# Attention scores from two fp32r parts, two heads stacked in the rows

## Chip, cores and metric
The kernel runs on one core of a Trainium2 chip. The metric is the device time of one execution in microseconds (us). Before the change it is 1395.34 us, the median of 3 runs (1394.68 to 1395.82).

## The reference, cut to what matters
Two layers on x of shape (4, 1024, 256). The change touches only the causal attention of the first: 16 heads of 16 channels on the layer-normed x.

```python
q = einsum('bld,dhe->blhe', x, Wq); k = einsum(... Wk); v = einsum(... Wv)
a = einsum('bqhd,bkhd->bhqk', q, k) / Dh ** 0.5
a = softmax(where(tril, a, -inf), axis=-1)
o = einsum('bhqk,bkhd->bqhd', a, v)
out = einsum('blhe,hed->bld', o, Wout)
```
The rest is a router with top-2 of 8 experts and a capacity of 1280 rows, their gated layers, then a second layer with a linear recurrence and a gated layer of quantised weights. All is computed to float32 accuracy.

## The kernel before
Work goes through four blocks, one after the other: projection (`build_project`), attention (`build_attend`), experts and finish. Each engine has its own written-out program; semaphores order them.

**Projection.** The rows of x are normalised, turned and split into two fp32r parts. Then a loop over 8 chunks of 512 rows, each of 4 steps `m` (two halves of query, two of key): TensorE makes one bank of 128x512 by 6 fp32r matmuls (`query_key`) and in steps 0 to 2 some values rows (2, 1 and 1 tiles of 6 matmuls); ScalarE writes the first bf16 part (L444), VectorE the rest of it in float32 (L589), ScalarE copies that to the second bf16 part (L436), GpSimd subtracts for the third (L319). GpSimd also writes the low parts of the next chunk's x (L310, two a chunk). SP stores the three parts to DRAM (`qk_parts`, 384 KB a step). Between these, VectorE and TensorE run a bisection for the router, one trial a step: VectorE L594, L596, L598, L572, L574, L578, then a count on TensorE (L375), which the next trial needs.

**Attention.** A unit is a quad of 4 heads of one batch row; there are 16. The product of query and key is taken as six products of bf16 parts (`TERMS`), laid out in the rows of one matmul: 6 x 16 = 96 rows (`STACK`), with 3 more for the row maxima (query side: minus the maximum in three bf16 parts, key side: ones). `load_term` loads each stack of 16 rows, 12 DMAs of 128 KB per unit. Row tiles (L873, `row_tile`) make scores of 128 queries against up to 512 keys, from which VectorE takes the row maximum (L989 with the causal mask where the tile has the diagonal, L993 without). Turned tiles (L918, in `scoreT`) make the scores again with keys in the partitions, 99 rows, so that the maximum is subtracted in the product; ScalarE applies exp (L964), GpSimd cuts the diagonal (L839), and values matmuls (L899, float32, four heads in four column groups) add into `outps`.

The order is a list of 12 slots a unit (`STEPS`): in slot s TensorE issues 4 turned tiles of this unit, after each of them one row tile of a later unit (`tiles_beside`), and after the third head the values of slot s-2 (`LAG`). Turned tiles are 512, 384, 256, 128, four times 512, then 512, 384, 256, 128 columns wide. The 48 row tiles of a unit (`TILES`) run head by head, each head over the 12 pairs of `HALVES`, so that every slot has 1536 columns of them. Three banks for each kind (`NSCORE`, `NTURNED`) are the slack between the engines. When the maxima of the next unit are complete, VectorE splits them in 6 steps (`split_max`), TensorE turns them (L879), ScalarE copies (L948) and SP writes them with 3 DMAs into the query stack (L775, `max_rows`); the next unit's first slot waits for them. SP loads the stacks of the unit after next plus one in slot 2.

Of the kernel before, what the change touches and what calls it, by code (L numbers as in the profile page):

```python
# [37 lines left out]
PARTS = 3  # L38
# [9 lines left out]
TERMS = [(0, 0), (0, 1), (1, 0), (1, 1), (0, 2), (2, 0)]  # L48
# [31 lines left out]
def build_constants(nc, ctx, g):  # L80
# [5 lines left out]
    g.identb = sb("identb", [P, P], BF16)  # L86
    filled = ctx.enter_context(nc.semaphore("filled"))
    cut = ctx.enter_context(nc.semaphore("cut"))
    with nc.Block() as block:
        @block.gpsimd  # L90
        def _(pool):
            nc.gpsimd.memset(g.ident[:, :], 0.0).then_inc(filled, 1)
            nc.gpsimd.memset(g.identb[:, :], 0.0).then_inc(filled, 1)
            pool.wait_ge(filled, 2)
            for t in (g.ident, g.identb):
                nc.gpsimd.affine_select(out=t[:, :], in_=t[:, :], compare_op=ALU.not_equal, fill=1.0,
                                        base=0, pattern=[[-1, P]], channel_multiplier=1).then_inc(cut, 1)
            pool.wait_ge(cut, 2)
# [13 lines left out]
def build_project(nc, g, x, Wq, Wk, Wv, router_w):  # L112
# [6 lines left out]
    with ExitStack() as ctx:  # L119
# [31 lines left out]
        rest = two("rest", [P, CHUNK])  # L151
        parts = two("parts", [P, MC, PARTS, CHUNK], BF16)
# [56 lines left out]
        rest_done = sem("rest_done")  # L209
        mid_done = sem("mid_done")  # L210
# [41 lines left out]
        with nc.Block() as block:  # L252
            @block.sync
            def _(sp):
# [17 lines left out]
                for i in range(0, B):  # L272
                    for s in range(2):
                        n = i * 2 + s
                        for m in range(MC):
                            sp.wait_ge(lo_done, PRIME + n * MC + m + 1)
                            sp.dma_start(g.qk_parts[m // KC, :, (m % KC) * P:(m % KC + 1) * P, chunk(i, s)].rearrange(
                                "r p t -> p r t"), parts[s][:, m, :, :]).then_inc(stored[s], 16)
# [10 lines left out]
            def _(pool):  # L289
# [37 lines left out]
            def _(pe):  # L327
# [33 lines left out]
                def query_key(n, s, m):  # L361
                    pe.wait_ge(rest_done, PRIME + n * MC + m - 1)
# [31 lines left out]
                pe.wait_ge(rest_done, PRIME + 2 * B * MC)  # L394
# [7 lines left out]
            def _(act):  # L402
# [31 lines left out]
                def mid(n, s, m):  # L434
                    act.wait_ge(rest_done, PRIME + n * MC + m + 1)
                    nc.scalar.copy(parts[s][:, m, 1, :], rest[m % 2][:, :]).then_inc(mid_done, 1)  # L436

                def body(i, s, more):
# [12 lines left out]
                    mid(n, s, MC - 1)  # L451
# [7 lines left out]
            def _(dve):  # L459
# [120 lines left out]
                def body(i, s, more):  # L580
# [4 lines left out]
                    for m in range(MC):  # L585
                        done = 2 + (n * MC + m) * TRIALSTEPS
                        dve.wait_ge(hi_done, PRIME + n * MC + m + 1)
                        dve.wait_ge(lo_done, PRIME + n * MC + m - 1)
                        nc.vector.scalar_tensor_tensor(out=rest[m % 2][:, :], in0=qk[m % 2][:, :],  # L589
                                                       scalar=DH ** -0.5 if m < KC else 1.0,  # L590
                                                       in1=parts[s][:, m, 0, :], op0=ALU.mult,
                                                       op1=ALU.subtract).then_inc(rest_done, 1)
# [51 lines left out]
HALVES = [(3, 0), (0, 0), (7, 0), (6, 1), (4, 0), (1, 0), (5, 0), (5, 1), (7, 1), (2, 0), (6, 0), (4, 1)]  # L644
TILES = [(h, qt, half) for h in range(4) for qt, half in HALVES]
# [34 lines left out]
def build_attend(nc, g, wg, wu):  # L680
# [3 lines left out]
    with ExitStack() as ctx:  # L684
# [12 lines left out]
        qst = [sb(f"qst{q}", [STACK + MAXROWS, 4, L], BF16) for q in range(QUADS)]  # L697
        kst = [sb(f"kst{q}", [STACK + MAXROWS, 4, L], BF16) for q in range(QUADS)]
# [3 lines left out]
        maxrest = sb("maxrest", [P, 4, QT], F32)  # L702
        maxparts = sb("maxparts", [P, MAXROWS, 4, QT], BF16)
        maxturned = sb("maxturned", [MAXROWS * 4 * QT, P], BF16)
# [57 lines left out]
        with nc.Block() as block:  # L762
# [182 lines left out]
            def _(act):  # L945
# [28 lines left out]

                for n in range(len(TERMS)):
                    load_term(act, 0, 0, 1, n)
# [992 lines left out]
```

## Time and profile before

| | us |
|---|---|
| median of 3 runs | 1395.34 |
| the profiled execution | 1390.35 |
| its span, first to last instruction | 1388.6 |
| TensorE busy | 1249.5 |
| VectorE busy | 1006.1 |
| ScalarE busy | 701.1 |
| GpSimd busy | 338.7 |

The time is that of one execution; the span is what its trace covers. Busy times are sums over the whole span, in which the four blocks differ. A matmul's length in the trace contains its latency, so the distance between two starts is what one costs in a dense row.

### The profile page before, as it was taken

Reading aid. Unit: us, or ns where it says so; the run is one execution under the profiler, and the core shown is the slowest. Engines: PE = TensorE matmul, PEld = TensorE weight load, DVE = VectorE, ACT = ScalarE, POOL = GpSimd, SP = SyncE. Lnnn points to the kernel's source line nnn. Section 1 sums busy time; section 2 is a strip of 40 time slices with the busy share of each in tenths; the row PEclk is TensorE's granted clock in tenths of the full one; section 3 lists DMA queues with packets and bytes.
Section 4 is the critical chain, followed back from the end, with each engine's and each line's share of the span. In section 5 each row is a group of like instructions: output and inputs, shape, how many; then the busy total and the mean of one; then the engine's idle time right before and its main releaser. Section 6 shows DMA issues by size and latency. Waiting matters only on the chain. (4 is left out here: it accounts for less than half of the span.)

```text
span 1388.6 us, 23173 instructions
## 1 busy us (share of the span) xinstructions
PE 1249.5 (90%) x8203; PEld 885.3 (64%) x8203; DVE 1006.1 (72%) x2607; ACT 701.1 (50%) x1462; POOL 338.7 (24%) x378
## 2 busy tenths in 40 slices
PE   6777547999999999999789999999978789999997
PEld 6666412333333333333289999999967778888887
DVE  7799967999999999988045564555633478888873
ACT  3355302777777777787644454455523433333332
POOL 1066471112111122277400000000030444444110
PEclk9999855999999999999989999999989899999999
DMA  8067798354566446621133123331220712222100
GB/s 299 2 154 177 162 157 166 51 79 63 75 85 87 67 63 84 84 66 52 56 141 129 50 92 118 130 129 39 103 99 32 219 31 62 69 69 70 37 16 31
DMA packets 119443, 128.28 MB, mean 92 GB/s; under 512 B 45140, under 2 KB 96022, under 8 KB 119328
## 3 DMA queue, kind: packets, MB, share of 16 engines
q1 hardware_dynamic: 112704, 112.37, 35.6%
q0 software_dynamic: 6144, 13.65, 3.6%
q10 hardware_dynamic: 480, 0.79, 0.4%
q8 instruction: 65, 1.06, 0.3%
q14 instruction: 50, 0.41, 0.1%
HBM read 85.08 MB, written 44.43 MB: 93 GB/s over the span
## 5 line engine op out<-in xcount | busy, mean ns | idle before, releaser
L964 ACT ACTIVATE probs<-scoreT 128x512 f32<-128x512 f32 (+3 forms) x768 | 329.1, 496 | 127.4 <-PE scoreT L918 122.0
L873 PE MATMUL score<-kst,qst 96*128 96x512 bf16 (+3 forms) x768 | 253.1, 345 | 28.8 <-DMA vst<-v_rows 22.7
L989 DVE CUSTOM_DVE_ANT_0 score<-score,queue 128x512 f32<-128x512 f32 (+3 forms) x512 | 245.4, 506 | 42.1 <-PE score L873 36.4
L918 PE MATMUL scoreT<-qst,kst 99*128 99x512 bf16 (+3 forms) x768 | 240.6, 333 | 10.1 <-issue 6.0
L918 PEld LDWEIGHTS scoreT<-qst,kst 99*128 99x128 bf16 x768 | 74.7, 99 | 189.8 <-ACT probs L964 135.1
L993 DVE TENSOR_REDUCE rowmax<-score 128x1 f32<-128x512 f32 x256 | 175.6, 686 | 6.8 <-PE score L873 6.7
L899 PE MATMUL outps<-probs,vst 128*17 128x512 f32 (+3 forms) x1536 | 161.9, 493 | 2.4 <-POOL probs L839 1.7
L839 POOL TENSOR_SCALAR_AFFINE_SELECT probs<-probs 128x512 f32<-128x512 f32 x128 | 81.9, 640 | 330.7 <-ACT probs L964 330.6
L873 PEld LDWEIGHTS score<-kst,qst 96*128 96x128 bf16 x768 | 76.1, 99 | 92.0 <-DMA vst<-v_rows 23.1
L1300 ACT CAST hhi<-hidden 128x320 fp32r<-128x320 f32 x128 | 59.0, 461 | 125.4 <-DVE hidden L1355 125.4
L1359 DVE TENSOR_TENSOR hlo<-hidden,hhi 128x320 fp32r<-128x320 f32 x128 | 65.1, 509 | 77.8 <-ACT hhi L1300 77.8
L1355 DVE TENSOR_TENSOR hidden<-act_out,ups 128x320 f32<-128x320 f32 x128 | 62.3, 487 | 62.7 <-ACT act_out L1296 40.3
L1206 POOL TENSOR_SCALAR fresh<-fresh 128x1536 f32<-128x1536 int32 x2 | 8.2, 4096 | 327.6 <-DMA fresh<-in_L_attn_Wout 327.6
L1725 ACT CAST fhhi<-fhidden 128x512 fp32r<-128x512 f32 x48 | 29.8, 621 | 86.3 <-DVE fhidden L1857 86.3
L989 DVE DVE_READ_ACCUMULATOR2_ANT rowmax<- 128x1 f32 x512 | 72.7, 142 | 0.0
L107 PE MATMUL yps<-split,fhhi 128*128 128x256 f32 x224 | 65.0, 290 | 6.8 <-DVE fhlo L1780 4.6
L1569 POOL DMA_INDIRECT answer<-answers,index x64 | 63.4, 991 | 23.5 <-issue 17.1
L819 POOL DMA_INDIRECT queues<-xn_all,slots x64 | 63.1, 986 | 15.5 <-issue 14.1
L899 PEld LDWEIGHTS outps<-probs,vst 128*17 128x17 f32 x1536 | 25.8, 95 | 62.8 <-ACT probs L964 45.8
L108 PE MATMUL yps<-split,fhlo 128*128 128x256 f32 x224 | 64.3, 287 | 0.0
L109 PE MATMUL yps<-split,fhhi 128*128 128x256 f32 x224 | 64.2, 287 | 0.0
L1296 ACT ACTIVATE act_out<-gps 128x320 f32<-128x320 f32 x128 | 55.5, 433 | 5.4 <-PE gps L109 5.4
(287 smaller groups left out, 3226.8 us busy)
## 6 DMA issues: line engine op xcount, KB each, us to landing
qk_parts<-parts SPq DMA_DIRECT2D x32, 384.0 KB, 2.7
qst<-qk_parts SPq DMA_DIRECT2D x96, 128.0 KB, 7.4
kst<-qk_parts SPq DMA_DIRECT2D x90, 128.0 KB, 7.9
fresh<-in_L_ffn_wg SPq DMA_DIRECT2D x8, 1024.0 KB, 7.1
fresh<-in_L_ffn_wu SPq DMA_DIRECT2D x8, 1024.0 KB, 9.1
raw<-in_L_ffn_wd SPq DMA_DIRECT2D x8, 1024.0 KB, 11.3
queues<-zeros SPq DMA_DIRECT2D x10, 512.0 KB, 7.1
queue<-queues SPq DMA_DIRECT2D x8, 640.0 KB, 5.1
```

The source lines that it names most:

```text
L107: nc.tensor.matmul(out, left[0], right[0], start=first, stop=False)
L108: nc.tensor.matmul(out, left[1], right[0], start=False, stop=False)
L109: return nc.tensor.matmul(out, left[0], right[1], start=False, stop=last)
L839: nc.gpsimd.affine_select(out=tile, in_=tile, compare_op=ALU.is_ge, fill=0.0, base=0, pattern=[[0, 4], [1, P]], channel_multiplier=-1).the ...
L873: nc.tensor.matmul(bank[:, 0:width], qst[q][0:STACK, h, qt * P:(qt + 1) * P], kst[q][0:STACK, h, k0:k0 + width], start=True, stop=True).th ...
L899: mm = nc.tensor.matmul(outps[32 * h:32 * h + VW, off:BANK], vst[q][:, j, h * VW:(h + 1) * VW], probs[s % 3][:, h, off:BANK], start=j == 0 ...
L918: nc.tensor.matmul(scoreT[m % NTURNED][:, off:BANK], kst[q][:, h, j * P:(j + 1) * P], qst[q][:, h, qc * BANK + off:(qc + 1) * BANK], start ...
L964: nc.scalar.activation(probs[s % 3][:, h, off:BANK], scoreT[m % NTURNED][:, off:BANK], ACT.Exp).then_inc(exp_done, 1)
L989: nc.vector.tensor_tensor_reduce(out=bank, in0=bank, in1=causal[:, BANK - width:BANK], scale=1.0, scalar=-3e38, op0=ALU.add, op1=ALU.max, ...
L993: nc.vector.tensor_reduce(top, bank, AX.X, ALU.max).then_inc(max_done, 1)
L1359: nc.vector.tensor_tensor(hlo[:, f, cols], hidden[n % 2][:, :], hhi[:, f, cols].bitcast(F32), ALU.subtract).then_inc(hlo_done, 1)
L1569: nc.gpsimd.indirect_dma_start(answer[k][s][:, t, :], None, g.answers, bass.IndirectOffsetOnAxis(ap=index[s][:, k, t:t + 1], axis=0)).then ...
```

## The change
Query and key are split into two fp32r parts instead of three bf16 ones, and three products are taken instead of six. A stack is then 48 rows (50 with the two parts of the maximum), and two heads stand in the rows of one tile: heads 0 and 2 from partition 0, heads 1 and 3 from partition 64. In the projection ScalarE writes the high part and VectorE the low part directly; the buffer `rest`, ScalarE's second copy and GpSimd's subtraction go. `load_term` issues two DMAs for each of six terms (12 of 128 KB as before, rows of 4 KB instead of 2). The maximum is split in 3 steps and written by 4 DMAs. The rows of ones are filled by 16 small DMAs of ScalarE's queue instead of memsets. The order of heads is 0, 1, 3, 2 for both kinds of tile, the row tiles of a slot are now the same (qt, half) of all four heads, and turned tiles of 128 columns are widened to 256.

```diff
-PARTS = 3
+PARTS = 2
-TERMS = [(0, 0), (0, 1), (1, 0), (1, 1), (0, 2), (2, 0)]
+TERMS = [(0, 0), (0, 1), (1, 0)]
...
-        rest = two("rest", [P, CHUNK])
-        parts = two("parts", [P, MC, PARTS, CHUNK], BF16)
+        parts = two("parts", [P, MC, PARTS, CHUNK], F32R)
...
-                    for m in range(MC):
-                        if 1 <= m <= KC and more:
-                            low_rows(n + 1, i + s, 1 - s, m - 1)
-                        pool.wait_ge(mid_done, PRIME + n * MC + m + 1)
-                        nc.gpsimd.tensor_tensor(parts[s][:, m, 2, :], rest[m % 2][:, :], parts[s][:, m, 1, :],
-                                                ALU.subtract).then_inc(lo_done, 1)
+                    if more:
+                        for c in range(KC):
+                            low_rows(n + 1, i + s, 1 - s, c)
...
-                        if m:
-                            mid(n, s, m - 1)
...
-                        dve.wait_ge(lo_done, PRIME + n * MC + m - 1)
-                        nc.vector.scalar_tensor_tensor(out=rest[m % 2][:, :], in0=qk[m % 2][:, :],
+                        nc.vector.scalar_tensor_tensor(out=parts[s][:, m, 1, :], in0=qk[m % 2][:, :],
...
-HALVES = [(3, 0), (0, 0), (7, 0), (6, 1), (4, 0), (1, 0), (5, 0), (5, 1), (7, 1), (2, 0), (6, 0), (4, 1)]
-TILES = [(h, qt, half) for h in range(4) for qt, half in HALVES]
+HALVES = [(3, 0), (2, 0), (1, 0), (0, 0), (7, 1), (6, 1), (5, 1), (4, 1), (4, 0), (5, 0), (6, 0), (7, 0)]
+TURNED_HEADS = (0, 1, 3, 2)
+ROW_HEADS = (0, 1, 3, 2)
+TILES = [(h, qt, half) for qt, half in HALVES for h in ROW_HEADS]
+NARROW = 2 * P
+GROUP = 64
+PAIRS = 2
...
-        qst = [sb(f"qst{q}", [STACK + MAXROWS, 4, L], BF16) for q in range(QUADS)]
-        kst = [sb(f"kst{q}", [STACK + MAXROWS, 4, L], BF16) for q in range(QUADS)]
+        qst = [sb(f"qst{q}", [P, PAIRS, L], F32R) for q in range(QUADS)]
+        kst = [sb(f"kst{q}", [P, PAIRS, L], F32R) for q in range(QUADS)]
...
+        def rows_of(h, count):
+            return slice(GROUP * (h % 2), GROUP * (h % 2) + count), h // 2
...
-            eng.dma_start(st[q][n * DH:(n + 1) * DH, :, :],
-                          g.qk_parts[side, part, 4 * DH * q:4 * DH * (q + 1), bass.ds(i * L, L)].rearrange(
-                              "(h d) t -> d h t", d=DH)).then_inc(stack_in[q], 16)
+            for a in range(2):
+                eng.dma_start(st[q][GROUP * a + n * DH:GROUP * a + (n + 1) * DH, :, :].bitcast(F32),
+                              g.qk_parts[side, part, 4 * DH * q:4 * DH * (q + 1), bass.ds(i * L, L)].rearrange(
+                                  "(h a d) t -> a d h t", a=2, d=DH)[a]).then_inc(stack_in[q], 16)
...
-                    nc.tensor.matmul(bank[:, 0:width], qst[q][0:STACK, h, qt * P:(qt + 1) * P],
-                                     kst[q][0:STACK, h, k0:k0 + width], start=True, stop=True).then_inc(score_done, 1)
+                    wide = width
+                    part, pair = rows_of(h, STACK)
+                    nc.tensor.matmul(bank[:, 0:wide], qst[q][part, pair, qt * P:(qt + 1) * P],
+                                     kst[q][part, pair, k0:k0 + wide], start=True, stop=True).then_inc(score_done, 1)
...
-                            nc.tensor.matmul(scoreT[m % NTURNED][:, off:BANK], kst[q][:, h, j * P:(j + 1) * P],
-                                             qst[q][:, h, qc * BANK + off:(qc + 1) * BANK],
+                            low = min(off, BANK - NARROW)
+                            part, pair = rows_of(h, STACK + MAXROWS)
+                            nc.tensor.matmul(scoreT[m % NTURNED][:, low:BANK], kst[q][part, pair, j * P:(j + 1) * P],
+                                             qst[q][part, pair, qc * BANK + low:(qc + 1) * BANK],
```

## Rows read from the trace of the kernel before

**Rows 1.** The page, part 1: busy us (share of the span) xinstructions of each engine.
```profile
PE 1249.5 (90%) x8203; PEld 885.3 (64%) x8203; DVE 1006.1 (72%) x2607; ACT 701.1 (50%) x1462; POOL 338.7 (24%) x378
```

**Rows 2.** Stretches: us, busy PE, PEld, DVE, ACT, POOL, PEclk, DMA share, GB/s.
```profile
66.00:160.00 94.00, 75.01 (x409) 60.85 (x409) 87.00 (x218) 47.66 (x76) 54.89 (x44) 1.00 0.72 163
...
191.00:217.00 26.00, 21.47 (x50) 5.15 (x51) 24.59 (x86) 0.00 (x0) 14.80 (x16) 0.50 1.07 199
217.00:231.00 14.00, 7.19 (x18) 1.72 (x17) 7.92 (x27) 0.26 (x1) 0.00 (x0) 0.50 1.08 180
231.00:685.00 454.00, 444.08 (x3109) 157.45 (x3107) 390.63 (x1325) 341.54 (x814) 133.40 (x177) 0.99 0.47 72
```

**Rows 3.** Groups by line, 74 to 155 us: busy us, mean ns, idle before.
```profile
L319 POOL TENSOR_TENSOR parts<-rest,parts 128x512 bf16<-128x512 f32 x28 | 35.1, 1252 | 31.7 <-ACT parts L436 31.7
...
L310 POOL TENSOR_TENSOR split<-turned_all,split 128x512 fp32r<-128x512 f32 x13 | 16.8, 1292 | 0.0
...
L596 DVE TENSOR_SCALAR bit<-bit 128x8 int32<-128x8 int32 x27 | 16.0, 594 | 0.0
...
L572 DVE TENSOR_TENSOR trial<-limit,bit 128x8 int32<-128x8 int32 x27 | 10.4, 385 | 0.9
...
L598 DVE TENSOR_TENSOR limit<-limit,grow 128x8 int32<-128x8 int32 x27 | 5.4, 199 | 0.0
```

**Rows 4.** Order of time, VectorE, projection: start us, us, instruction.
```profile
104.02 0.69 DVE L589 SCALAR_TENSOR_TENSOR rest<-qk,parts 128x512 f32<-128x512 f32 x1 [0.16 <-ACT parts L444]
...
106.26 0.69 DVE L589 SCALAR_TENSOR_TENSOR rest<-qk,parts 128x512 f32<-128x512 f32 x1
```

**Rows 5.** Order of time, TensorE, start of the attention.
```profile
191.16 1.14 PE L873 MATMUL score<-kst,qst 96*128 96x512 bf16 x3 [22.66 <-DMA vst<-v_rows]
...
216.80 0.34 PE L879 MATMUL small<-identb,maxparts 128*96 128x128 bf16 x1 [2.34 <-DVE maxparts L1020]
...
230.78 0.59 PE L918 MATMUL scoreT<-qst,kst 99*128 99x512 bf16 x1 [6.03 <-issue]
```

**Rows 6.** DMA: packets of 264 to 282 us; GB/s in 40 slices of 219 to 236 us.
```profile
DMA packets 2162, 2.15 MB, mean 119 GB/s; under 512 B 1264, under 2 KB 1264, under 8 KB 2160
...
GB/s 169 159 121 140 169 178 111 135 169 164 135 140 169 164 135 155 151 176 139 106 145 169 306 297 165 251 405 405 443 386 405 424 395 414 405 337 106 0 0 0
```

**Rows 7.** Order of time, TensorE, one steady unit.
```profile
353.62 0.84 PE L899 MATMUL outps<-probs,vst 128*17 128x384 f32 x8
...
355.01 0.38 PE L918 MATMUL scoreT<-qst,kst 99*128 99x512 bf16 x1
355.23 0.38 PE L873 MATMUL score<-kst,qst 96*128 96x512 bf16 x1
...
363.24 1.05 PE L899 MATMUL outps<-probs,vst 128*17 128x512 f32 x8
364.22 0.39 PE L918 MATMUL scoreT<-qst,kst 99*128 99x512 bf16 x1
...
382.12 0.84 PE L899 MATMUL outps<-probs,vst 128*17 128x384 f32 x8
```

**Rows 8.** Order of time, fp32r matmuls and a weight load in dense stretches.
```profile
102.23 0.39 PE L109 MATMUL qk<-split 128*128 128x512 f32 x1
...
102.46 0.39 PE L107 MATMUL qk<-split 128*128 128x512 f32 x1
102.46 0.19 PEld L108 LDWEIGHTS qk<-split 128*128 128x128 f32 x1
...
1000.06 0.28 PE L107 MATMUL dps<-split,hhi 128*128 128x256 f32 x1
1000.18 0.28 PE L108 MATMUL dps<-split,hlo 128*128 128x256 f32 x1
```

**Rows 9.** Order of time, VectorE, row tiles of the first unit.
```profile
198.70 0.69 DVE L993 TENSOR_REDUCE rowmax<-score 128x1 f32<-128x512 f32 x1
...
199.30 0.56 DVE L989 CUSTOM_DVE_ANT_0 score<-score,queue 128x384 f32<-128x384 f32 x1
```

More of the change, by code:

```diff
@@ L92, in _ @@
             nc.gpsimd.memset(g.ident[:, :], 0.0).then_inc(filled, 1)
[L93 to L98, printed above, removed]
+            pool.wait_ge(filled, 1)
+            nc.gpsimd.affine_select(out=g.ident[:, :], in_=g.ident[:, :], compare_op=ALU.not_equal, fill=1.0,
+                                    base=0, pattern=[[-1, P]], channel_multiplier=1).then_inc(cut, 1)
+            pool.wait_ge(cut, 1)
 BITS = 30
@@ L711, in build_attend @@
         small = psum("small", [P, TPC, P])
[L712 removed]
+        turned_max = small[0:MAXROWS * 4 * QT, 0, :]
         sent = ctx.enter_context(nc.semaphore("sent"))
@@ L719, in build_attend @@
         causal = g.queue[:, 0:BANK // D, :].rearrange("p t d -> p (t d)")
+        ones = g.queue[0:PAIRS * L // P, BANK // D, 0:P]
         expert_in = [ctx.enter_context(nc.semaphore(f"expert_in{m}")) for m in range(2)]
@@ L774, in max_rows @@
                     for r in range(MAXROWS):
-                        sp.dma_start(qst[q][STACK + r:STACK + r + 1, :, :].rearrange("o h t -> o (h t)"),
-                                     maxturned[r * 4 * QT:(r + 1) * 4 * QT, :]).then_inc(max_in[q], 16)
+                        for a in range(2):
+                            row, first = GROUP * a + STACK + r, (2 * r + a) * PAIRS * QT
+                            sp.dma_start(qst[q][row:row + 1, :, :].rearrange("o h t -> o (h t)").bitcast(F32),
+                                         maxturned[first:first + PAIRS * QT, :].bitcast(F32)).then_inc(max_in[q], 16)
                 def slot(i, k):
@@ L854, in _ @@
                 pool.wait_ge(mask_cut, PRIME + 1)
-                for q in range(QUADS // 2, QUADS):
-                    nc.gpsimd.memset(kst[q][STACK:STACK + MAXROWS, :, :], 1.0).then_inc(ones_set, 1)
+                nc.gpsimd.memset(ones, 1.0).then_inc(ones_set, 1)
                 for n in range(EARLY):
@@ L960, in slot @@
                         act.wait_ge(pv_done, PRIME + u * NS + s - 2)
-                        for h in range(4):
-                            m = 4 * s + h
+                        for n, h in enumerate(TURNED_HEADS):
+                            m = 4 * s + n
                             act.wait_ge(scoreT_done, PRIME + u * 4 * NS + m + 1)
@@ L965, in slot @@
                                                  ACT.Exp).then_inc(exp_done, 1)
-                            if s == TURN_MAX and h == 1 and exists(i, unit + 1):
-                                act.wait_ge(max_in[unit % QUADS], PRIME + 16 * MAXROWS * (row + 1))
+                            if s == TURN_MAX and n == 1 and exists(i, unit + 1):
+                                act.wait_ge(max_in[unit % QUADS], PRIME + 32 * MAXROWS * (row + 1))
                                 copy_max(u + 1)
@@ L976, in _ @@
                     load_term(act, 0, 0, 1, n)
+                act.wait_ge(ones_set, PRIME + 2)
+                for q in range(QUADS):
+                    for a in range(2):
+                        for r in range(MAXROWS):
+                            row = GROUP * a + STACK + r
+                            act.dma_start(kst[q][row:row + 1, :, :].rearrange("o h t -> o (h t)").bitcast(F32), ones).then_inc(ones_in, 16)
                 copy_max(0)
@@ L985, in row_tile @@
                     width = min(BANK, (qt + 1) * P - half * BANK)
-                    top, bank = rowmax[unit % 2][:, half, h, qt:qt + 1], score[t % NSCORE][:, 0:width]
+                    place = (h % 2) * PAIRS + h // 2
+                    top, bank = rowmax[unit % 2][:, half, place, qt:qt + 1], score[t % NSCORE][:, 0:width]
                     if half * BANK + width == (qt + 1) * P:
```

67 lines of the change are left out of this document (25 added, 42 removed).

## The prediction
> **What bounds the kernel now.** I read the page's busy line first, then the table of stretches, then the order of time inside three stretches. The busy line says TensorE 90%, VectorE 72% [rows 1], but over stages that differ. The stretches that the change touches are 66 to 160 us (projection), 191 to 231 us (first unit) and 231 to 685 us (attention) [rows 2]; all behind 691 us is the same code. In the projection VectorE is the fullest (87.0 of 94 us), in the attention TensorE (444 of 454 us, VectorE 391), at full clock (0.99). From 191 to 231 us the DMA share is above 1.0 and TensorE's clock 0.50.
>
> A unit is one quad of heads of one batch row: 12 slots, each with 4 turned score matmuls (T), 4 row tiles (R) and one group of values matmuls (V). V groups of the same slot stand at 353.62 and 382.12 us [rows 7]: 28.5 us a unit. A 512-column score matmul is followed by the next 0.22 us later, that is 0.43 ns a column or one column a cycle at 2.4 GHz; a 512-column V blocks TensorE for 0.98 us (363.24 to 364.22) [rows 7]. A unit has 96 score matmuls of 384 columns in the mean: 36,864 x 0.43 ns = 15.8 us. Its V groups (six of 512 columns, two each of 384, 256 and 128) are 4608 columns x 1.91 ns = 8.8 us. The other 3.9 us are transposes, changes between score and V matmuls, and waits. So a unit is TensorE's work nearly end to end, with VectorE at 391/454 x 28.5 = 24.5 us close behind.
>
> **The projection.** ScalarE's second copy and GpSimd's subtraction (L319) go, VectorE writes the low part itself; its instruction count per step stays. What GpSimd's work costs VectorE is seen in two tiny instructions of 128x8: L596 takes 594 ns and L572 385 ns in the mean, their like L598 199 ns [rows 3]. Over 32 steps that is 32 x (0.395 + 0.186) = 18.6 us of blocking, on the chain that sets the step (the bisection's count goes VectorE, TensorE, VectorE). GpSimd's tensor work there is 32 x 1.25 (L319) + 16 x 1.29 (L310) = 61 us; L310's 21 us stay, and its two instructions now stand back to back. With two thirds of the blocking gone: -12 us of the 94. Check: an undisturbed step is 2.24 us (104.02 to 106.26) [rows 4] against 94/32 = 2.94 in the mean; 32 x 0.70 = 22 us is the most that could go, but in the step with eight values rows (12 matmuls of 256 columns beside 6 of 512) TensorE alone needs 12 x 0.12 + 6 x 0.23 = 2.8 us [rows 8], so some stays. A second floor is new: the stores grow from 384 to 512 KB each, 32 x 0.13 MB = +4.2 MB. The stretch moved 163 GB/s x 94 us = 15.3 MB at a share of 0.72, that is 226 GB/s if full; 19.5 MB need 86 us. I take -8 us (the DMA floor), ends -3 (half the blocking moves to L310's pair) and -16 (wider rows of 2 KB cost less per byte, and all of L319's blocking goes).
>
> The Trainium skill, page "SBUF — State Buffer", section "Who interferes with whom", says that a VectorE instruction in a two-port mode and a GpSimd instruction exclude each other for a whole instruction. By that rule the trace agrees: L596 and L572 are stretched while TENSOR_TENSOR runs on POOL. It would also have L310's pair block up to 2 x 1.29 us per chunk, the -3 end.
>
> **The first unit.** Four heads' stacks are loaded from 174.6 us on; the first row tile starts at 191.16 us, its wait 22.66 us on a DMA; 48 row tiles run at VectorE's pace; the row maxima are transposed at 216.80 us; the first T starts at 230.78 us, 14 us later [rows 5]. In those 14 us the row-maximum DMAs stand behind the loads. So the DMA backlog sets this end, not the tiles. Bytes and counts of the loads stay (12 of 128 KB and one of 272 KB per quad), but each now writes 16 partitions x 2 rows of 4 KB instead of 4 of 2 KB, and successive ones alternate between partitions below and above 64. In steady state such loads run at a mean of 119 GB/s, with the packets of the other kind in it; once the weights (128 partitions, 4 KB) are alone in the queue the rate goes to 405 GB/s [rows 6]. So the 16 rows limit, not the memory. If alternation lifts the rate to 150 GB/s, the quad arrives at 187 us, the tiles end at 213 and T starts at about 217: -14 us. If not, 0. I take -5, nearer the row of today. Fewer splitting steps for the maximum (3 instead of 6), the memsets that go and the 16 small DMAs that fill the rows of ones all lie inside the same wait; if the backlog went, the three steps would give 0.6 us, and 16 DMAs on ScalarE's queue would still have 30 us.
>
> The skill's same page, section "Door 1: The DMA port swizzle", says a transfer to 16 partitions reaches four of 16 ports, at about 104 GB/s, and that partitions 64 up use other ports; but also that two transfers at once hardly gain (+6%). The row's 119 GB/s agrees with the first half. By its first half alone this is rival 1 below, by its second it is 0.
>
> **The attention, per unit.**
> (a) Type: fp32r matmuls of 512 columns follow each other in 0.23 us (102.23 to 102.46), of 256 in 0.12 (1000.06 to 1000.18) [rows 8], bf16 ones in 0.22: +0.01 us x 96 = +1.0 us.
> (b) T of 128 columns are widened to 256: 8 x 0.06 = +0.5 us.
> (c) R of 128 columns stay (8 a unit), now in fp32r. No row shows this type below 256 columns. Below: by columns, 0. Above: V, fp32 proper, takes 1.91 ns a column, so 0.25 instead of 0.06 us: 8 x 0.19 = +1.5. I take +1.1: both types read four bytes an element, and a row of it being as cheap at 256 says little of 128.
> (d) Overlap: in the order T0 R0 T1 R1 T3 R3 V T2 R2, with heads 0 and 2 in partitions 0 up and heads 1 and 3 in 64 up, matmuls in turn change halves only at R0 to T1 (V stands in the other place). T1 and R0 have the same width in every slot now, as the tiles of a slot are one (qt, half): 512 in six slots, 384, 256 and 128/256 in two each. Gain at most 6 x 0.21 + 2 x (0.16 + 0.11 + 0.05) = 1.9 us. Nothing excludes 0. I take -1.9.
> (e) Weights: an fp32r weight load is 190 ns long, hidden in dense stretches (0.12 us spacing). Where a T waits for an exp, its load starts after the wait; +0.08 us at some of 48: 0 to +1.0, I take +0.2.
> (f) Balance. Before, the row tiles of every slot are 1536 columns; now 2048, 1536, 1024 or 512, in the slots where T is as wide. VectorE takes 0.60 us for a 512-column reduction (198.70 to 199.30) [rows 9]. A slot of four 512s is 2.4 us of it plus the normalisation in slots 4 and 8. TensorE in such a slot: 8 x 0.23 - 0.21 + V. With V of 256 and 128 columns (slots 4, 5) and 0.1 for the change to V that is 2.2 and 2.0 us: VectorE is late by 0.2 + 0.4 us and the normalisation. With V of 512 (slots 6 to 8) it is 2.7 us, TensorE again. Three score banks let VectorE lag by two tiles (1.2 us), so most is absorbed. Against this, in the narrow slots TensorE waits today for VectorE at 512-wide tiles, about 1.2 of the 28.5 us (what is left of the 3.9 after transposes and changes, an estimate); with narrow tiles there that goes. I take -0.5 (0.7 of waits left); ends -1.1 and +1.6 (every slot costs the larger of the two engines).
> Sum: 1.0 + 0.5 + 1.1 - 1.9 + 0.2 - 0.5 = +0.4 us. Units with row tiles beside them: 14 (the last two have none or a third, so (a), (b) there are in ScalarE's shade): +5.6 us. Ends: -1.6 x 14 = -22 (c, e at 0, f at -1.1), and +2.9 x 14 = +41 (c +1.5, e +1.0, f +0.8, overlap kept).
> The fourth row-maximum DMA (4 x 0.6 us of issue instead of 3) has three slots, 6.3 us, before the next unit; if late, up to 1 us per unit.
>
> The skill's page "TensorE: Matmul & The Clock Gate", section "Part 3: Packing small matmuls — row/col tiling", says that a weight load overlaps a running matmul only when their row groups differ. By it, six of eight score matmuls here would show their weight load, some 0.1 us each, over 100 us in all. The rows speak against it: dense fp32r matmuls on the same 128 rows stand 0.12 us apart while a load is 190 ns long.
>
> **Sum.** -8 - 5 + 5.6 = -7.4 us on the profiled 1390.35 us (span 1388.6): 1383. The three timed runs have their median 5.0 us above that execution, so 1388 for the median.
>
> **Rivals.**
> 1. The loads do reach both halves and the narrow R cost by columns: first unit -14, attention +0.4 - 1.1 = -0.7 x 14 = -10, projection -8: -32 us, 1363. For: 405 GB/s in the row. Against: adjacent transfers must really overlap. Chance 0.15.
> 2. VectorE becomes the bound of a unit. Place: slots 4, 5, 8 and 0, price (f) at +1.6 instead of -0.5, +2.1 x 14 = +29 us, total +22: 1417; at half of that lag +7: 1403. It decides once VectorE is late by more than two tiles, 1.2 us, at the end of slot 5. For: 0.6 us plus a normalisation is close to it. Against: slots 6 and 7 give 0.3 and 0.7 us back. Chance 0.18.
> 3. R0 and T1 don't overlap (each waits for the other's end, or T1's semaphore from ScalarE comes late): (d) at 0, +1.9 x 14 = +27, total +19: 1414. Nothing in the trace shows two of this kind beside each other, though V's four heads do so in columns. Chance 0.12.
> 4. The clock falls to 1.2 GHz in attention, as it is from 191 to 231 us where TensorE is 21.5 of 26 us busy at VectorE's pace. Every fall of 10 us costs about 5. Against: 0.99 over 454 us, and the work per slot is as dense. Chance 0.04.
> 5. The parts cancel to within 0.2%: 0.11.
> Forecast: 0.40.
>
> **Range and chances.** 0.2% (2.8 us) is about what can be told from no change. Faster: forecast 0.38, rival 1 0.15, the mildest end of 2 0.01: 0.54. Same: rival 5 0.11 and the forecast's upper end 0.02: 0.13. Slower: 2 to 4, 0.17 + 0.12 + 0.04 = 0.33. The range 1360 to 1414 takes in rivals 1 and half of 2 and 3; the likeliest case alone is 1376 to 1391.
>
> **What would show it.** Projection: L596 near 0.3 us in the mean, the stretch near 86 us, ending at 152. First unit: from loads' start to the first T 51 us (56 now), and the median landing of the loads below 16.9 us. Attention: V to V 28.9 us a unit; T1 starting within 0.03 us of R0; narrow R to the next T 0.2 us; waits for rowmax in slots 5 and 0. Wrong would be: a unit under 28 or over 30 us, or a projection that keeps its 94.

## The result, and the profile after

The changed kernel took 1681.05 us (median; 1662.53 to 1706.62), the kernel before 1395.17 us: a ratio of 1.195, interval 1.1891 to 1.2008. It is slower by 286 us, far outside the range of 1360 to 1414. The profiled execution of it took 1690.12 us, 9 us above the median.

The page of the changed kernel: busy us by engine, and the granted clock in 40 slices.
```profile
PE 1564.5 (93%) x8203; PEld 1097.2 (65%) x8203; DVE 1011.5 (60%) x2557; ACT 698.0 (41%) x1430; POOL 291.2 (17%) x343
...
PEclk7698556555555555555555579999999879999999
```

Against [rows 1], VectorE and ScalarE did the same work (1011.5 and 698.0 us, before 1006.1 and 701.1). TensorE has the same 8203 matmuls but 1564.5 us of them instead of 1249.5. The granted clock says why: from the start of the attention to its end the digits stand at 5, once at 6. The same in stretches (columns as in [rows 2]):

```profile
66.00:160.00 94.00, 74.95 (x412) 61.47 (x410) 84.32 (x226) 33.22 (x46) 17.74 (x14) 0.97 0.88 221
300.00:400.00 100.00, 100.00 (x406) 48.52 (x405) 56.16 (x175) 45.26 (x105) 10.18 (x16) 0.50 0.29 44
600.00:700.00 100.00, 100.00 (x408) 48.77 (x408) 55.90 (x175) 45.00 (x103) 10.18 (x16) 0.50 0.29 44
```

In the attention TensorE is busy for 100.00 of 100 us at a granted clock of 0.50 (1.2 GHz), where before it stood at 0.99 [rows 2]. VectorE has fallen to 56 of 100 us: it is far from being the bound. The costliest groups of TensorE from 300 to 900 us (line, shape, count, busy us, mean ns) show the same:

```profile
L916 PE MATMUL scoreT<-qst,kst 50*128 50x512 f32 x288 | 159.4, 751 | 0.0
L870 PE MATMUL score<-kst,qst 48*128 48x512 f32 x288 | 145.3, 643 | 0.0
L895 PE MATMUL outps<-probs,vst 128*17 128x512 f32 x592 | 141.1, 1046 | 0.0
```

The values matmul (L895) isn't touched by the change, and it is slow too. Its group of eight blocked TensorE for 0.98 us [rows 7]; here, order of time, TensorE of the changed kernel, it blocks it for 1.84 (499.04 to 500.88), and a 256-column score matmul is followed by the next after 0.21 us (501.69 to 501.90) where 0.12 is the pace at 2.4 GHz [rows 8]:

```profile
499.04 1.91 PE L895 MATMUL outps<-probs,vst 128*17 128x512 f32 x8
500.88 0.69 PE L916 MATMUL scoreT<-qst,kst 50*128 50x384 f32 x2
...
501.69 0.41 PE L916 MATMUL scoreT<-qst,kst 50*128 50x256 f32 x1
501.90 0.41 PE L870 MATMUL score<-kst,qst 48*128 48x256 f32 x1
```

The length of a unit is read from ScalarE's copy of the turned row maxima, one a unit (changed kernel first, then before):

```profile
350.16 0.25 ACT L947 CAST maxturned<-small 64x128 fp32r<-64x128 f32 x1
...
399.63 0.25 ACT L947 CAST maxturned<-small 64x128 fp32r<-64x128 f32 x1
```
```profile
397.44 0.25 ACT L948 COPY maxturned<-small 96x128 bf16<-96x128 bf16 x1
...
425.95 0.25 ACT L948 COPY maxturned<-small 96x128 bf16<-96x128 bf16 x1
```

That is 49.47 us a unit against 28.51. From the first such copy to the last there are 15 units: 727.7 us (214.51 to 942.23) against 441.6 (217.18 to 658.82), so 286 of the 300 us by which the profiled execution is longer than the one before come from here. Another 16 us stand behind the last copy, most of them in the last unit, which also runs at 0.50. What lies ahead gave 8.7 us (the first T at 222.11 us, before 230.78 [rows 5]).

Three things changed at once for a score matmul: its type, the number of rows that it uses (48 or 50, before 96 and 99), and its order, in which one pair a slot (R0 and T1) stands in different halves of the rows. Theory A: the rows of the array that are at work, counted over time, set the granted clock; two matmuls beside each other in the two halves count together. Rival B: the fp32r type does it. Rival C: the new order of tiles (its waits, or its uneven slots) does it.

### The profile page after: what moved, and what is told of

It is laid out like the page before. It is cut to its first block and busy times, and to the rows that moved or that the text cites. A ratio compares the mean times of both kernels' runs of the same rounds, so it can differ in the third digit from the quotient of the medians.

```text
span 1688.4 us, 23055 instructions
## 1 busy us (share of the span) xinstructions
PE 1564.5 (93%) x8203; PEld 1097.2 (65%) x8203; DVE 1011.5 (60%) x2557; ACT 698.0 (41%) x1430; POOL 291.2 (17%) x343
## 5 line engine op out<-in xcount | busy, mean ns | idle before, releaser
L963 ACT ACTIVATE probs<-scoreT 128x512 f32<-128x512 f32 (+3 forms) x768 | 340.8, 493 | 415.9 <-PE scoreT L916 409.0
L995 DVE CUSTOM_DVE_ANT_0 score<-score,queue 128x256 f32<-128x256 f32 (+3 forms) x512 | 241.6, 513 | 219.3 <-PE score L870 217.1
L916 PE MATMUL scoreT<-qst,kst 50*128 50x512 f32 (+2 forms) x768 | 362.6, 647 | 3.7 <-ACT probs L963 3.7
L916 PEld LDWEIGHTS scoreT<-qst,kst 50*128 50x128 f32 x768 | 178.2, 291 | 281.7 <-issue 198.2
L870 PE MATMUL score<-kst,qst 48*128 48x512 f32 (+3 forms) x768 | 338.2, 555 | 24.6 <-DMA vst<-v_rows 23.6
L895 PE MATMUL outps<-probs,vst 128*17 128x512 f32 (+3 forms) x1536 | 277.4, 814 | 0.7 <-POOL probs L835 0.7
L870 PEld LDWEIGHTS score<-kst,qst 48*128 48x128 f32 x768 | 199.6, 311 | 69.7 <-DMA vst<-v_rows 24.0
L999 DVE TENSOR_REDUCE rowmax<-score 128x1 f32<-128x512 f32 x256 | 164.3, 685 | 93.2 <-PE score L870 93.2
L895 PEld LDWEIGHTS outps<-probs,vst 128*17 128x17 f32 x1536 | 29.2, 109 | 74.4 <-ACT probs L963 66.3
```

Of the source, the lines that this page charges most:

```text
L870: nc.tensor.matmul(bank[:, 0:wide], qst[q][part, pair, qt * P:(qt + 1) * P], kst[q][part, pair, k0:k0 + wide], start=True, stop=True).then ...
L895: mm = nc.tensor.matmul(outps[32 * h:32 * h + VW, off:BANK], vst[q][:, j, h * VW:(h + 1) * VW], probs[s % 3][:, h, off:BANK], start=j == 0 ...
L916: nc.tensor.matmul(scoreT[m % NTURNED][:, low:BANK], kst[q][part, pair, j * P:(j + 1) * P], qst[q][part, pair, qc * BANK + low:(qc + 1) * ...
L963: nc.scalar.activation(probs[s % 3][:, h, off:BANK], scoreT[m % NTURNED][:, off:BANK], ACT.Exp).then_inc(exp_done, 1)
L995: nc.vector.tensor_tensor_reduce(out=bank, in0=bank, in1=causal[:, BANK - width:BANK], scale=1.0, scalar=-3e38, op0=ALU.add, op1=ALU.max, ...
L999: nc.vector.tensor_reduce(top, bank, AX.X, ALU.max).then_inc(max_done, 1)
```

## The experiments

**Fewer rows alone.** The kernel before in all else: bf16, its own order, no pairs. Both score matmuls use 48 rows (the other products of parts, and the row maximum, are left out).

```
-  qst[q][0:STACK, h, ...], kst[q][0:STACK, h, ...]        # row tiles, 96 rows
+  qst[q][0:48, h, ...], kst[q][0:48, h, ...]
-  kst[q][:, h, ...], qst[q][:, h, ...]                    # turned, 99 rows
+  kst[q][0:48, h, ...], qst[q][0:48, h, ...]
```

> The kernel before, with both score matmuls (row tiles and turned tiles) on rows 0 to 47 of the stacks instead of 96 and 99; type, columns, order, loads and all else as before. It leaves out three of the six products and the row maximum. Theory A (the clock of the attention follows how many rows of the array work): the granted clock of the attention falls from 0.99 to about 0.5 and the time goes to 1600 to 1700 us. Rival B (the type fp32r with its longer weight loads keeps the clock down): clock 0.99, time 1395 within 10 us. Rival C (the order, with narrow slots and overlapped pairs, does it): as B.

Measured: 1646.97 us, 1.1803 (1.1769 to 1.1838). Stretches of it:

```profile
400.00:500.00 100.00, 100.00 (x390) 28.36 (x389) 57.43 (x175) 46.20 (x98) 9.53 (x15) 0.50 0.30 39
500.00:600.00 100.00, 99.38 (x616) 32.22 (x614) 82.36 (x277) 66.72 (x158) 15.87 (x25) 0.87 0.49 68
```

One edit, less work in the array, and the loss is there, in time and clock as theory A had it: 51.65 us a unit at 0.50. From 526 to 608 us the clock was granted in full by itself, and the units there took 28.89 us: the same instructions at either level. So neither B nor C is needed.

**Half of the score matmuls with 48 rows** (row tiles alone; they leave out the other products).

> The kernel before, with only the row tiles on 48 rows; turned tiles keep 99. It leaves out three of the six products in the scores from which the maximum is taken. Theory A: half of the score work at half the rows; if the clock has a threshold between, it is 1.0 or 0.5 for most of the attention, otherwise it alternates; time between 1395 and 1650. Rivals B and C: clock 0.99 and 1395 within 10 us.

Measured: 1664.05 us (1635.67 to 1692.43), the clock going to and fro (0.77, 0.63, 0.85, 0.66 in the four stretches of 100 us from 300 us). Its time doesn't measure the clock alone, as another cost came in. At full clock a unit of it takes 35.93 us, where 48 rows in both took 28.89. Matmuls of 48 and of 99 rows follow each other here by 0.32 us, where two of 99 and 96 rows do by 0.22 [rows 7]:

```profile
341.83 0.39 PE L918 MATMUL scoreT<-qst,kst 99*128 99x512 bf16 x1
342.15 0.39 PE L873 MATMUL score<-kst,qst 48*128 48x512 bf16 x1
342.47 0.39 PE L918 MATMUL scoreT<-qst,kst 99*128 99x512 bf16 x1
```

The 0.10 us more is as long as the weight load between them (98 ns): it is no longer hidden where the height changes.

**A dose.** The same edit with 64 and with 80 rows.

> As e1, but 64 rows instead of 48. It leaves out two of the six products and the row maximum. If rows in use count one by one, the clock is up for longer than in e1 (82 + 44 us of it) and the time between 1395 and 1600; if only halves of the array count, as e1: 1647 within 40 us.

> As e1, but 80 rows, which reach into the other half of the array. It leaves out one of the six products and the row maximum. If halves count: clock 0.99, 1395 within 10 us. If rows count one by one with the limit between 80 and 96: lower clock for a part, 1400 to 1600.

| rows of a score matmul (bf16) | time, us | granted clock in the attention |
|---|---|---|
| 48 | 1646.97 | mostly 0.50 |
| 64 | 1440.56 (1423.11 to 1458.02) | 1.0 for 362 us, 0.50 in the last 116 (in the execution of 1458.02 us) |
| 80 | 1400.43, ratio 1.0055 (1.0021 to 1.0089) | 1.0 for 427 us |
| 96 and 99 (before) | 1395.17 | 0.99 over 454 us |

The stretches from 450 to 500 us of the three kernels, 48 rows, 64 rows, 80 rows:

```profile
450.00:500.00 50.00, 50.00 (x197) 13.97 (x190) 28.24 (x86) 22.36 (x47) 4.45 (x7) 0.50 0.31 38
```
```profile
450.00:500.00 50.00, 49.51 (x352) 17.05 (x350) 45.86 (x157) 37.94 (x89) 8.24 (x13) 1.00 0.64 84
```
```profile
450.00:500.00 50.00, 49.53 (x354) 17.79 (x351) 46.11 (x160) 37.16 (x89) 8.25 (x13) 1.00 0.63 81
```

TensorE is busy for 50.00, 49.51 and 49.53 of 50 us. A busy share near 100% does not tell which clock is granted; the rows do. And 64 rows are not as 48, though both lie in one half: it isn't the halves that count. With the rows, what stands in them changes too (the smaller parts are the ones left out), and no run takes the two apart.

**All 128 rows in fp32r.** The changed kernel with both heads' rows in each score matmul and the padding rows zero (scores of two heads are summed, the row maximum isn't subtracted). No pair can run side by side now.

```
-  return slice(GROUP * (h % 2), GROUP * (h % 2) + count), h // 2
+  return slice(0, P), h // 2
```

> The changed kernel with every score matmul over all 128 rows of the stacks (both heads at once, the unused rows zero, cleared ahead of the loads, which adds some 10 to 20 us at the start; the rows of ones are zero, so no maximum is subtracted). It leaves out the separation of the two heads. Type, column counts, order and number of matmuls as in the changed kernel; no two run beside each other. Theory A (rows at work set the clock): clock near 1.0 in the attention and a unit of 29 to 31 us, time 1400 to 1430. Theory B (type) and C (order, narrow slots): clock 0.50, unit 51 us, time above 1700.

Measured: 1460.69 us, 1.0482 (1.0461 to 1.0503). The clock is back:

```profile
400.00:500.00 100.00, 100.00 (x629) 57.80 (x628) 83.58 (x269) 67.68 (x160) 15.28 (x24) 1.00 0.44 67
```

B falls, since the type is the change's, and C too, since the order is. Theory A had the clock right and the times too low: the unit is 31.83 us, not 29 to 31, and the whole 1460.69, not 1400 to 1430. Of the 65 us over the kernel before, 29 stand ahead of the copy of the first unit's maxima (246.63 us, before 217.18), as the loads wait for the zeroing.

**More pairs.** The changed kernel has one pair in a slot, two of its eight score matmuls. These two have three pairs and four.

```
-  TURNED_HEADS = (0, 1, 3, 2);  ROW_HEADS = (0, 1, 3, 2)
+  TURNED_HEADS = (0, 1, 2, 3);  ROW_HEADS = (0, 1, 2, 3)      # three pairs
+  TURNED_HEADS = (0, 2, 1, 3);  ROW_HEADS = (1, 3, 0, 2)      # four pairs
```

> The changed kernel with the heads in the order 0, 1, 2, 3 for both kinds of tile: three changes between the halves without values matmuls between them, where the changed kernel has one. Theory A (rows at work): overlapped pairs have both halves on, so the clock is at 1.0 for a larger part of the attention than in the changed kernel (0.50), and the time falls below 1681 by 40 us or more. Rival B (type): clock stays at 0.50; only the overlap itself gives, 2 x 0.32 us (a 384-column matmul at 1.2 GHz) x 12 x 14 = 108 us at most. Rival C (overlap is what lowers the clock): not faster.

> The changed kernel with turned heads in the order 0, 2, 1, 3 and row tiles in the order 1, 3, 0, 2, so that each turned tile stands beside a row tile of the other half: eight score matmuls in the time of four. Theory A: both halves work in nearly all score time, the clock is 1.0 for most of the attention; then VectorE bounds a unit at 24.5 us or more: 1340 to 1400 us. Rival B: clock 0.50, overlap gives at most 3 x 0.32 x 12 x 14 = 161 us of 1681: 1520. Rival C: 1681 or more.

Measured: 1580.46 us (1.1327, 1.1244 to 1.1410) and 1469.10 us (1.0529, 1.0498 to 1.0559), against 1681 with one. With three pairs the clock goes to and fro, units of 31.18 us at full clock and 48.43 at half; with four it is mostly full, 30.26 us a unit. Its stretches:

```profile
300.00:400.00 100.00, 96.33 (x636) 43.21 (x636) 82.01 (x279) 66.77 (x162) 16.91 (x27) 0.94 0.50 75
400.00:500.00 100.00, 96.67 (x614) 43.22 (x617) 80.38 (x264) 64.76 (x154) 15.45 (x25) 0.86 0.42 64
```

Less of TensorE's time is busy than in the changed kernel (96 against 100 us), and it has more clock. Of the 212 us between one pair and four the overlap itself gives little: at half clock a unit takes 49.47 us with one pair and 48.43 with three. The rest comes with the share of time at full clock. That two matmuls beside each other count as the rows of both is what theory A says, and these runs fit it. Its 1340 to 1400 us for four pairs missed all the same, as the clock still fell in places and a unit took 30.26 us at full clock, where 24.5 or more was expected.

**The new order of tiles alone**, in the kernel before (bf16, 96 and 99 rows):

```
-  HALVES = [(3, 0), (0, 0), (7, 0), (6, 1), ...]
-  TILES = [(h, qt, half) for h in range(4) for qt, half in HALVES]
+  HALVES = [(3, 0), (2, 0), (1, 0), (0, 0), (7, 1), ...]
+  TILES = [(h, qt, half) for qt, half in HALVES for h in range(4)]
```

> The kernel before, with only the order of the row tiles changed to that of the changed kernel (the four heads of one (qt, half) in a slot, wide with wide). My step on balance had it at -0.5 us a unit: 1395 - 7 = 1388, the rival (VectorE bound in the wide slots) at +1.6 a unit: 1418. The clock should stay at 0.99 by theory A; by theory C it would fall.

Measured: 1420.82 us, 1.0195 (1.0178 to 1.0212), at a clock of 1.0; the unit is 30.60 us, +2.1. Idle time ahead of the weight loads of four units, first the kernel before (340.43 to 454.46 us), then this one (350.04 to 472.45):

```profile
L873 PEld LDWEIGHTS score<-kst,qst 96*128 96x128 bf16 x192 | 18.7, 98 | 12.1 <-DVE rowmax L993 2.5 <-DVE rowmax L989 1.9
...
L879 PEld LDWEIGHTS small<-identb,maxparts 128*96 128x96 bf16 x4 | 0.5, 119 | 1.7 <-DVE maxparts L1020 1.7
```
```profile
L873 PEld LDWEIGHTS score<-kst,qst 96*128 96x128 bf16 x192 | 18.7, 97 | 19.0 <-DVE rowmax L989 6.3 <-DVE rowmax L993 4.1
...
L879 PEld LDWEIGHTS small<-identb,maxparts 128*96 128x96 bf16 x4 | 0.5, 119 | 5.5 <-DVE maxparts L1020 5.5
```

The row tiles' loads wait 6.9 us more and those of the maxima 3.8 more, 2.7 us a unit, mostly for VectorE: about the 2.1 that the unit lost. This is the prediction's rival 2. At its +1.6 us a unit it would cost 22 us over 14 units; the order alone cost 27 (against 1393.46 us, which the kernel before took beside it).

**Type and order taken apart.** The 128-row kernel with the old order of tiles, and that one again with nothing widened (`NARROW = P`).

> The fp32r kernel of the run with all 128 rows (both heads' rows together in every score matmul, the padding rows zero, the row maximum's rows not subtracted, so scores of two heads are summed) with the tile order of the kernel before in place of that of the change. If order and type add up, the unit falls from 31.83 us by the 2.10 us that the order alone cost in bf16, to 29.7 us, and the time from 1460.69 to about 1400 us (clock 2.4 GHz in the attention from a little after its start). If the fp32r score matmuls themselves are what VectorE waits for, the unit stays above 31 us.

> As the run before it (fp32r, all 128 rows, scores of two heads summed, the kernel before's tile order) but with no widening: score matmuls of 128 columns stay 128 columns wide. A 128-column fp32r matmul took 0.06 us in the trace of the 128-row run, as its columns say, so the eight widened ones of a unit give back 8 x 0.06 = 0.5 us: unit 29.2 us, time about 7 us under the run before it. If fp32r below 256 columns were slower (four times, as the widening supposes), a 128-column matmul would take 0.21 us and the unit would not fall at all, or rise by up to 1.3 us with 16 narrow ones of row tiles and turned.

Measured: 1450.21 us (1.0411, 1.0392 to 1.0430) and 1448.09 us (1.0396, 1.0376 to 1.0416), units of 30.91 and 30.93 us. Both expectations missed (that nothing fell without the widening was the second one's alternative, but not by slow narrow matmuls). The order costs 0.9 us a unit in fp32r (31.83 less 30.91), not the 2.1 of bf16: costs of two engines don't add. And the widening costs nothing. What remains against 28.51 is +2.4 us a unit, and it isn't waits for VectorE: those ahead of the row tiles' loads were 1.6 us in 240. It is in the weight load, here of the last of these kernels and then of the kernel before (mean ns after the comma):

```profile
L923 PEld LDWEIGHTS scoreT<-qst,kst 128*128 128x128 f32 x372 | 69.8, 188 | 68.5 <-ACT probs L970 54.8 <-issue 4.5
```
```profile
L918 PEld LDWEIGHTS scoreT<-qst,kst 99*128 99x128 bf16 x171 | 16.6, 98 | 38.3 <-ACT probs L964 27.4 <-issue 3.2
```

An fp32r load is 188 ns long, a bf16 one 98. Behind a 512-column matmul both are hidden (379.53 to 379.76 us in fp32r, 0.23); behind a values group, or behind a narrow matmul, only the short one is. In order of time, TensorE of the kernel with nothing widened:

```profile
381.23 0.50 PE L923 MATMUL scoreT<-qst,kst 128*128 128x512 f32 x1
381.56 0.28 PE L877 MATMUL score<-kst,qst 128*128 128x256 f32 x1
```
```profile
377.47 0.27 PE L877 MATMUL score<-kst,qst 128*128 128x128 f32 x1
377.59 0.33 PE L923 MATMUL scoreT<-qst,kst 128*128 128x128 f32 x1
377.75 0.45 PE L877 MATMUL score<-kst,qst 128*128 128x512 f32 x1
```

The first T behind a values group takes 0.33 us to the next matmul where bf16 has 0.22 to 0.23 there and elsewhere [rows 7]; with one in each of 12 slots that is 1.3 of the 2.4 us. Two matmuls of 128 columns in turn take 0.12 and 0.16 us, not 0.06. Added up over five units of both traces, what stands right behind a 128-column score matmul takes 0.8 us a unit more, and the other 512-column ones 0.3 (0.23 us each, before 0.22). So widening a narrow one to 256 fills time that the next load needs anyway.

The Trainium skill, page "TensorE: Matmul & The Clock Gate", section "Weight-path perf modes — Fast Weight Load (FWL) and DoubleRow", says that a full 128-column load runs faster for types other than fp32. The trace agrees: 98 against 188 ns.

**A candidate.** The changed kernel with four pairs and 1536 columns of row tiles in every slot, each head at another width, so that VectorE's work is even (`HALVES` is in another order too).

```
+  TILES = [(h,) + HALVES[(s + 3 * n) % 12] for s in range(12) for n, h in enumerate(ROW_HEADS)]
```

> The changed kernel with all heads of a unit in pairs of the two row halves (turned heads 0, 2, 1, 3; row heads 1, 3, 0, 2) and a new order of row tiles in which each slot has 1536 columns of row tiles (the four heads take different widths in one slot), in place of 2048 in some slots and 1024 in others. Theory A (the rows of the array at work set the granted clock; the tile order overloads VectorE in the wide slots): at 2.4 GHz the unit falls from 30.26 us (all pairs with the order of the change) to about 28.5 us, as before. A slot with uneven pairs overlaps less, so part of the attention may stand at 1.2 GHz; estimate 1400 us if none does and 1470 us if a quarter does. Rival (the tile order costs nothing when heads are paired; the 30.26 us come from the pairs themselves): the unit stays within 0.3 us of 30.26.

Measured: 1473.14 us (1442.99 to 1484.76), 1.0433 (1.0342 to 1.0525). At full clock its unit is 29.4 us, 0.9 less than with the change's order and within 0.9 of the kernel before. But the clock was full for less of the time:

```profile
400.00:450.00 50.00, 49.05 (x302) 21.39 (x301) 38.74 (x129) 29.66 (x75) 9.37 (x15) 0.83 0.41 61
500.00:550.00 50.00, 49.77 (x237) 20.72 (x233) 32.43 (x104) 25.80 (x61) 6.37 (x10) 0.54 0.33 52
```

Two matmuls of unequal widths run beside each other only for the shorter one's time; by theory A that is the reason, but it wasn't tried by itself. What the even slots gave, the clock took. No kernel tried here beats the one before.

**The projection.** Its gain was half of what was forecast, 3.9 of 8 us. The changed kernel with GpSimd's subtraction (L304) on a quarter of the columns from the third chunk on:

```
+  half = slice(0, CHUNK if n < 2 else CHUNK // 4)
```

> The changed kernel with GpSimd's subtraction in the projection done for a quarter of the columns from the third chunk on (the low part of x is stale in the rest, so query, key and values are off). It asks what held the projection's gain to 3.9 us where 8 were forecast. If GpSimd's back-to-back pair is what holds the chain of the bisection (two instructions of 128x8 on VectorE took 1.27 and 1.20 us behind it in place of 0.17 each), a chunk of four steps falls from 11.74 us to 10.2 (11.74 less most of 2.13, with the stores' DMA share then at 1.0 as the floor), and the first row tile stands near 179 us in place of 187.29. If the stores' DMAs are the floor already (share 0.88), the chunk stays within 0.3 us of 11.74 and the first row tile within 2 us of 187.3. The attention is untouched: the granted clock stays at 1.2 GHz there for most of its length, and the time near 1680 us less what the projection gives.

Measured: a chunk of four steps fell from 11.74 to 10.09 us, and the first row tile from 187.29 to 178.04, as the first theory there said. (The whole took 1651.12 us, 1621.05 to 1681.19 in two runs; its attention is at half clock for most of its length, and how long differs from run to run.) GpSimd and VectorE, order of time, first of the changed kernel:

```profile
105.27 2.53 POOL L304 TENSOR_TENSOR split<-turned_all,split 128x512 fp32r<-128x512 f32 x2 [9.20 <-ACT split L423]
...
105.32 1.27 DVE L581 TENSOR_TENSOR limit<-limit,grow 128x8 int32<-128x8 int32 x1
106.62 1.20 DVE L556 TENSOR_TENSOR trial<-limit,bit 128x8 int32<-128x8 int32 x1
```
```profile
102.44 0.88 POOL L305 TENSOR_TENSOR split<-turned_all,split 128x128 fp32r<-128x128 f32 x2 [9.22 <-ACT split L424]
...
102.47 0.45 DVE L582 TENSOR_TENSOR limit<-limit,grow 128x8 int32<-128x8 int32 x1
102.95 0.39 DVE L557 TENSOR_TENSOR trial<-limit,bit 128x8 int32<-128x8 int32 x1
```

2.47 us fell to 0.84: 1.63 of the 1.65 us that the chunk gained. Only now do the stores' DMAs fill the stretch, at 264 GB/s and not at the 226 that the prediction took for full:

```profile
90.00:140.00 50.00, 45.68 (x260) 37.52 (x259) 46.03 (x137) 21.73 (x30) 4.41 (x10) 1.00 1.01 264
```

## Why the prediction was wrong

**The step that failed is the clock of the attention.** The sum kept it at 0.99; rival 4 had the right mechanism, 1.2 GHz there, at a chance of 0.04. Against it stood "0.99 over 454 us, and the work per slot is as dense". The same number of columns at the same pace isn't the same work: each score matmul uses 48 to 50 of the array's rows, where it used 96 to 99. The run with 48 rows in bf16 shows that this alone is enough, the one with 128 rows in fp32r that neither type nor order nor widening does it, and those with more pairs that the overlap doesn't either. The price "every fall of 10 us costs about 5" was near: a unit that takes 31.47 us at full clock took 49.47 at half, so 10 us at half clock cost 3.6. But the fall lasted 710 us. The range left the case out, so no other term could have saved it.

The Trainium skill, page "TensorE: Matmul & The Clock Gate", Part 1, section "What's actually happening", has the clock follow how busy TensorE has been of late. Read as the busy line of a profile, that rule gives full clock here; the rows have 100.00 of 100 us busy at 0.50, and the measurement decides.

**The sum's attention term, +0.4 us a unit, was wrong as well, which the clock hides.** The changed kernel itself has no steady unit at full clock, but the run with the smaller subtraction has one, and its attention is the change's. Order of time, ScalarE's copies of it, at a granted clock of 1.00 between the two:

```profile
244.23 0.25 ACT L948 CAST maxturned<-small 64x128 fp32r<-64x128 f32 x1
...
275.70 0.25 ACT L948 CAST maxturned<-small 64x128 fp32r<-64x128 f32 x1
```

That is 31.47 us, +3.0 where +0.4 was forecast. It lies between 31.83 without pairs and 31.18 with three. By 14 units and the 8.7 us gained ahead of them that makes about +33 us, or 1428 (an estimate): a slower kernel even if the clock had stayed, and outside the range too.
- (a), (c), (e), forecast +1.0, +1.1 and +0.2, together 2.3: measured +2.4 with nothing widened. The total came out by luck, as the parts did not (and the sum's lower end, -1.6 us a unit, adds up to -1.5). (a)'s 0.01 us a matmul is there where matmuls are dense, but that is a few tenths a unit. (c) had narrow fp32r matmuls slow in themselves. (e) had the exposed load at 0.2, and it is most of the cost, at 12 values groups and behind narrow matmuls.
- (b), widening, +0.5: measured 0.0 (30.91 against 30.93).
- (d), overlap, -1.9: it exists. R0 at 223.58 and T1 at 223.60 us in the changed kernel are within the 0.03 us that was promised, so rival 3's mechanism is out, though its price nearly came true:

```profile
223.58 0.63 PE L870 MATMUL score<-kst,qst 48*128 48x512 f32 x1
223.60 0.79 PE L916 MATMUL scoreT<-qst,kst 50*128 50x512 f32 x1
```

  But its size was far off: one pair a slot against none is 31.47 against 31.83, 0.4 us, and three pairs give 0.65 (the kernel without pairs also uses more rows, so this is no pure difference). In the wide slots a pair gives little, as VectorE's reduction sets the pace. Order of time in the kernel of four pairs, row tiles of 512 columns 0.60 us apart:

```profile
500.48 0.50 PE L870 MATMUL score<-kst,qst 48*128 48x512 f32 x1
500.82 0.40 PE L916 MATMUL scoreT<-qst,kst 50*128 50x512 f32 x1
501.08 0.50 PE L870 MATMUL score<-kst,qst 48*128 48x512 f32 x1
...
501.68 0.50 PE L870 MATMUL score<-kst,qst 48*128 48x512 f32 x1
```

  0.60 us is VectorE's time for such a tile [rows 9].
- (f), balance, -0.5 with +1.6 as its upper end: measured +2.1 in bf16, +0.9 in fp32r. The sign was wrong. With (d) that closes the sum: 2.4 + 0.9 - 0.4 = 2.9 of the 3.0 us. The buffers of two tiles did not absorb four wide tiles in each of six slots. Rival 2 had this mechanism at 0.18, and it was the likelier case at full clock.

**Ahead of the attention** one number held and one gave half. Projection, forecast -8, ends -3 and -16: -3.9 us (first row tile 191.16 [rows 5] to 187.29). The floor assumed for -8 was the stores; the run with the smaller subtraction shows that what held it was the -3 end, GpSimd's pair, as VectorE's two small instructions take 1.27 and 1.20 us behind it, and that the stores' floor lies lower, at 10.1 us a chunk. L579, in L596's place, was near 0.3 us or below (0.16), because the block had moved to its neighbours: the sign that was promised for L596 came true without the gain. First unit, forecast -5: -4.8 us (34.8 us from the first row tile to the first T, before 39.6). Rival 1's faster loads are out: the first row tile starts 17.4 us after the loads' start, before 16.5, and the last stack is in 40.1 us after it, before 42.3. What went lies behind the maxima's transpose, where 14 us became 8.1 (214.05 to 222.11), as the DMAs of the row maxima landed 5 to 6 us after their issue, before about 12. No run tells what freed them, and -5 was picked between -14 and 0, so that it came out is luck.

## What to carry to other kernels

Before a matmul's contraction is cut to half the rows, ask what the clock does: in these runs a TensorE-bound stretch that filled 96 rows ran at 2.4 GHz, and the same with 48 rows mostly at 1.2, though it was just as busy, and the half clock cost more (31.47 us a unit against 49.47) than any packing of rows gave back here. If two half-height matmuls are to stand in for one tall one, pair as many as you can, at equal widths: here more pairs meant more time at full clock, and four pairs of unequal widths had less of it than four of equal ones. Keep matmuls of small and of full height apart, and check the granted clock on one short run before working out tenths of a microsecond. When a bf16 matmul becomes fp32r, price its weight load behind each change of kind and each narrow matmul, not its columns.

## What the runs showed of the hardware

- The granted clock followed the rows in use: 48 rows mostly 0.50, 64 rows full for 362 us and then half, 80 rows full for 427 us, with TensorE busy for about 99% of the time or more in all three from 300 to 600 us. With 48 rows the same instructions ran at either level (28.89 and 51.65 us a unit in one execution).
- Two matmuls in different halves started 0.02 us apart and ran at once, and a kernel with more of such pairs held the full clock for longer.
- A weight load took 98 ns in bf16 and 188 ns in fp32r; a 128-column fp32r matmul took no more than 0.06 us by itself (377.41 to 377.47 in the last of the 128-row kernels).
- A change of height between matmuls in turn cost about 0.10 us, in bf16 at full clock: at every score matmul where 48 and 99 rows alternated (0.32 us apart, 0.22 otherwise). At full clock a unit took 28.89 us with 64 rows and 28.43 with 80 for the same reason: the group of four transposes of 128 rows and the change to the next T took 0.59 us among matmuls of 64 rows (343.09 to 343.68) and 0.44 among those of 80 (338.43 to 338.87), and the step into them from a 128-column matmul 0.15 and 0.05.
- Open: whether the granted clock follows the number of rows or what stands in them.
